# Adding the causal mask to attention scores: on TensorE into PSUM, or on VectorE in place

### What is the reference?

```
scores = jnp.einsum('bqhd,bkhd->bhqk', q, k) * DH ** (-0.5)
causal = jnp.tril(jnp.ones((s, s), dtype=bool))
scores = jnp.where(causal, scores, jnp.finfo(scores.dtype).min)
attn = jax.nn.softmax(scores, axis=-1)
out = jnp.einsum('bhqk,bkhd->bqhd', attn, v)
```

### What does the change do?

TensorE no longer multiplies the identity by the mask ahead of the diagonal block's score product. VectorE waits for the scores, adds the mask to the diagonal bank in place, waits for that sum, and then takes the minimum.

```diff
@@ scores(m)
         for kb in range(nb):
             k0 = 1024 * c + 512 * kb
-            diagonal = 2 * c + kb == g
-            if diagonal:
-                TE.matmul(ps[:, 2 * (m % 2) + kb, :], eye[:], mask[:], start=True, stop=False)
             i = TE.matmul(ps[:, 2 * (m % 2) + kb, :], qz[:, h, 128 * g:128 * (g + 1)],
-                          kvt[:, G, 0, k0:k0 + 512], start=not diagonal, stop=True)
+                          kvt[:, G, 0, k0:k0 + 512], start=True, stop=True)
         i.then_inc(s_mm, 1)
@@ minima(m)
         VE.wait_ge(s_mm, m + 1)
+        if c == pl.unit[u][1] // 2:
+            bank = ps[:, 2 * (m % 2) + nb - 1, :]
+            VE.tensor_tensor(bank, bank, mask[:], op=OP.add).then_inc(mk, 1)
+            VE.wait_ge(mk, 2 * u + m % 2 + 1)
         VE.tensor_reduce(n1, sm, axis=AX, op=OP.min).then_inc(mn, 1)
```

More of the change, by code:

```diff
@@ L194, in build_program @@
     wq_in = [sem(f"wq_in{i}") for i in range(4)]
-    s_mm, mn, ex, nm_ok, f_ok, pd, ls, comb, sc, pv_mm, z_cp = (
-        sem(n) for n in ("s_mm", "mn", "ex", "nm_ok", "f_ok", "pd", "ls", "comb", "sc",
+    mk, s_mm, mn, ex, nm_ok, f_ok, pd, ls, comb, sc, pv_mm, z_cp = (
+        sem(n) for n in ("mk", "s_mm", "mn", "ex", "nm_ok", "f_ok", "pd", "ls", "comb", "sc",
                          "pv_mm", "z_cp"))
```

### What does the profiler show before the change?

How to read it: one execution, slowest core, us unless ns; L and a number is a source line. 1 busy time by engine, 2 the same in 40 slices (tenths; PEclk the granted TensorE clock), 3 DMA queues, 4 the chain that set the end, 5 groups by cost and what they waited for, 6 DMA issues and landing times.

```text
span 2427.9 us, 35747 instructions; the slowest of 8 cores (2402.9 to 2427.9 us)
## 1 busy us (share of the span) xinstructions
PE 2304.2 (95%) x10048; PEld 1060.0 (44%) x10048; DVE 1567.1 (65%) x2317; ACT 937.8 (39%) x2037; POOL 634.3 (26%) x226
## 2 busy tenths in 40 slices
PE   8999988999989888779799999999999999999997
PEld 3444434444444444334344444444444444444443
DVE  1232227888778777747667767676676766766666
ACT  0042236666656565521232333323333233332335
POOL 0000000000000001112464445444454444554442
PEclk9999999999999999989899999999999999999999
DMA  9845647889969969993754444444444444444443
GB/s 295 266 102 172 171 110 141 179 171 201 194 143 189 211 144 203 196 232 75 199 187 180 180 157 156 159 179 182 158 156 158 176 182 162 157 157 174 183 163 139
DMA packets 441727, 421.22 MB, mean 173 GB/s; under 512 B 377536, under 2 KB 377792, under 8 KB 410176
## 3 DMA queue, kind: packets, MB, share of 16 engines
q1 hardware_dynamic: 407408, 335.55, 47.8%
q10 hardware_dynamic: 34128, 83.38, 13.2%
HBM read 319.23 MB, written 8.39 MB: 135 GB/s over the span
## 4 chain that ended last, share of the span: by engine, by line
PE 78%; DVE 7%; issue 4%; DMA 4%; SPq 3%; ACT 2%; ACTq 0%; DVEq 0%
PE ps L1032 32%; PE ps L979 17%; PE ps L403 9%; PE ps L477 6%; PE ps L393 5%; PE ps L717 4%; DVE nst L505 4%; DMA pt<-pr 3%; SPq L699 3%; PE ps L461 3%; PE ps L442 2%; DVE pr L548 2%; ACT pr L578 1%; PE ps L441 1%; ACT jnk L1096 1%
## 5 line engine op out<-in xcount | busy, mean ns | idle before, releaser
L1032 PE MATMUL ps<-yT,lw 128*128 128x512 f16 x3584 | 846.6, 380 | 14.4 <-DMA yT<-ylast 8.8
L1229 POOL TENSOR_TENSOR lw<-fst,fst 128x1024 f16<-128x1024 f32 x192 | 568.4, 2988 | 607.1 <-PE ps L1032 581.2
L1032 PEld LDWEIGHTS ps<-yT,lw 128*128 128x128 f16 x3584 | 350.7, 98 | 441.8 <-issue 22.4
L979 PE MATMUL ps<-wd,gated 128*128 128x512 f16 x2048 | 511.5, 379 | 2.7 <-DVE gated L1122 1.8
L505 DVE TENSOR_REDUCE nst<-ps 128x1 f32<-128x1024 f32 (+1 forms) x320 | 356.1, 1114 | 140.0 <-PE ps L442 138.8
L578 ACT ACTIVATE pr<-ps,nst 128x1024 f16<-128x1024 f32 (+1 forms) x320 | 329.2, 1029 | 290.9 <-DVE nst L505 286.6
L1135 DVE SCALAR_TENSOR_TENSOR f<-ps,f 128x512 f32<-128x512 f32 x480 | 330.5, 689 | 162.2 <-PE ps L979 151.9
L477 PE MATMUL ps<-wqh,xqr 128*128 128x512 f32 x768 | 394.6, 607 | 4.5 <-DMA xqr<-xqt 4.5
L979 PEld LDWEIGHTS ps<-wd,gated 128*128 128x128 f16 x2048 | 199.7, 98 | 246.2 <-issue 6.6
L681 POOL CAST wo<-wost 128x2048 f16<-128x2048 f32 x16 | 30.5, 1911 | 1028.5 <-DMA wost<-wo 997.7
L403 PE MATMUL ps<-wkv,x 128*128 128x512 f16 x1024 | 221.2, 379 | 0.0
(11 more groups left out here) (91 smaller groups left out, 1583.7 us busy)
## 6 DMA issues: line engine op xcount, KB each, us to landing
fst<-wg SPq DMA_DIRECT2D x64, 1024.0 KB, 6.5
fst<-wd SPq DMA_DIRECT2D x64, 1024.0 KB, 8.6
fst<-wu SPq DMA_DIRECT2D x62, 1024.0 KB, 6.5
xqr<-xqt ACTq DMA_DIRECT2D x96, 256.0 KB, 3.6
stg<-xT ACTq DMA_DIRECT2D x20, 1024.0 KB, 6.5
wost<-wo ACTq DMA_DIRECT2D x64, 256.0 KB, 5.5
stg<-xT SPq DMA_DIRECT2D x12, 1024.0 KB, 11.3
wqh<-wq ACTq DMA_DIRECT2D x48, 256.0 KB, 4.6
```

The source lines that it names most:

```text
L979: i = TE.matmul(ps[:, 4 + n % 4, :], gatedT[4 * (e % 2) + j][:, c0:c0 + 128], w[:, j, :], start=(j == 0), stop=(j == 3))
L1032: mm = TE.matmul(ps[:, bank, :], w_of(n, i)[:, c, :], yT[Y_OF[i]][:, c, :], start=(first and c == 0), stop=(c == 7), skip_group_check=not ...
L1229: GP.tensor_tensor(flat(w_of(n, i)), x, y, op=op).then_inc(l_g, 1)
```

### What were the times without the change?

| what | before |
|---|---|
| time, median of 3 runs (lowest, highest) | 2440.01 us (2426.75, 2725.34) |
| profiled execution: its time, its span | 2428.97 us, 2427.9 us |
| spans of the 8 cores in it | 2402.9 to 2427.9 us |
| busy share of the span: TensorE, VectorE, ScalarE, GpSimd | 95%, 65%, 39%, 26% |
| scores: first and last product | 340.7 and 1057.3 us |
| mean granted clock of TensorE, slowest core | 0.986 |

### What happened to the run time?

The kernel now needs 1.1% more time.

| what | before | after |
|---|---|---|
| median of all runs | 2433.38 us (4 runs) | 2448.06 us (4 runs) |
| ratio to before, 95% interval | | 1.0109 [1.0056, 1.0163] |
| same kernel in a second comparison | 2414.88 us | 2446.63 us, 1.0128 [1.0100, 1.0156] |
| first to last score product, median of the 8 cores | 700.0 us | 725.5 us |

The kernel became about 1.1% slower, 26 us, and nearly all of it lies in attention, whose stretch from the first to the last score product grew by 25.5 us. The ratios, and the single times and clocks given for the experiments, leave out executions in which the cores of a die ran at a markedly lower clock (such as one of 2725.34 us of the kernel before), while the medians of the table hold all of them.

What follows compares the result with a forecast made beforehand. It held that no engine is full in attention and that TensorE and VectorE share the loop of scores, minimum and exponential. From 2440 us, 52 us of exposed additions less 28 us returned by TensorE gave 2464 us, range 2428 to 2505 us.

Steps and rivals of the forecast that it cites:

- two terms: In attention: 52 us of VectorE's additions exposed, against 28 us that TensorE gives back, about 24 us longer.
- the loop through the exponential: In attention: scores, minimum, exponential and the scores two steps later, shared by TensorE and VectorE; all added VectorE time lies there.
- The step that failed: TensorE in attention: dropping 128 mask products at 0.22 us each takes away 28 us of work, returned in full.
- The second term: VectorE between scores and exponential: 128 additions of about 0.8 us, 101 us in all, somewhat over half exposed, 52 us.
- The rival: Attention: TensorE is the true limit, VectorE's 139 us of waiting absorb the additions, 28 us return, 2412 us; no separate chance.

### Why was the prediction right, with two terms that offset each other?

**The main cause.** The kernel became slower because VectorE's addition stands in the loop of scores, minimum, exponential and next scores, and its length is only partly hidden. With the mask products kept and the addition put in front of the minimum alone, the kernel took 1.0147 times as long, 35 us, the whole loss. With a VectorE operation of about that length (767 ns against 692) behind the minimum it was 1.0060, and with the addition cut to 64 columns attention took 6 us longer than with neither product nor addition, where the full addition takes 27 to 29 us longer.

**Direction and size.** The prediction was 2464 us, 24 us or 1.0% above the 2440 us it started from, within 2% as the likeliest outcome, and a range of 2428 to 2505 us. Measured were 2448.06 us against 2433.38 us, by the ratio 1.1%, about 26 us. The direction holds, and the size of the sum.

**What it read rightly.** It held that the addition would take 0.689 us by the nearest row and 0.8 us with its hand-over; measured were 0.692 us, and 0.10 us until the minimum. It held that VectorE's busy time would rise from 551 us to about 640 us in attention; on the same core and windows it rose to 629.8 us. It put the cost at the loop through the exponential, and there it is: TensorE's waits for exponentials on core 3 grew from 45.5 to 91.1 us.

**The step that failed.** It let the 128 dropped mask products return their full 28 us. Dropped alone they returned nothing that shows: 2411 and 2414 us against 2410 to 2418 us, and a stretch of 698.9 against 700.0 us. In company of the addition they were worth 4 to 9 us (35 us longer with the products kept, 31 and 26 us by the two measurements without them), less than the intervals resolve. On the median core TensorE's busy time fell by 16 us and not by 28. Waits for transposed probabilities took 12 us and those for exponentials 4 us, and that adds up to the 16. For the missing 12 us the granted clock is the likely place for the larger part, an estimate: read in windows of 10 us over attention, it stood at the lower level of 1.2 GHz for 25 us before and for 45 us without the products (means of the eight cores), and 20 us more there cost up to 10 us of work at 2.4 GHz. That part is argued from the windows and wasn't isolated, and why the waits for the transposes grew stays open.

**The second term, off the other way.** It took somewhat over half of the 101 us of additions to be exposed, 52 us. Measured were 26 to 35 us, a quarter to a third: 35 us with the products kept, and 26 and 31 us by the two measurements of the change itself, whose dropped products return nothing or little. So 52 - 28 stood for 35 less the 4 to 9 us that the products may return. The sum came out near because both terms were too large, and that is luck and not reading.

**The rival.** The other side was that TensorE at 94.6% busy is the true limit and VectorE's 139 us of waiting take the additions in, for 2412 us. Neither half holds: VectorE's waits for scores did shrink, from 120.0 to 46.5 us on the median core, but about 20 us of the loss came from the place of the addition, which no idle time elsewhere takes in, and the 28 us did not return.

**Two places for one sum.** The Trainium skill ("PSUM — Partial Sum Buffer", section "The four PSUM rules") says of a value other than 0 that a sum in PSUM is to start from: put it through TensorE as an identity product, or add it after the sum has been taken out of PSUM. The kernel before does the first, and the kernel after is close to the second, but adds in place. The runs price them here: 0.22 us of a pipelined TensorE against 0.8 us in front of a waiting exponential. The Trainium skill ("VectorE: DVE Perf Modes", section "The perf-mode tier table (the rule you actually need)") holds a `tensor_tensor` with a PSUM operand to its slowest mode, 1×, for which its 2293 ns for 2048 elements give an estimate of at most 1.12 ns an element. The rows agree: the additions of 512 and of 64 columns differ by (692 - 226) / (512 - 64) = 1.04 ns for each further column.

### What carries over to other kernels?

A short product that TensorE issues back to back can be the cheapest place for a mask, even on the engine that looks fullest. Price an added operation by where it stands: about the same time of VectorE cost 35 us between scores and exponential and 15 us behind the minimum. And do not book removed work of the busiest engine at its full length in a stage where it also waits: drop it alone and see, since here 28 us of it were worth nothing that showed.

### What did the runs show of the hardware?

TensorE's price was not symmetric around the same state: 28 us of products more cost 18 us [12, 23], and 28 us less saved nothing within the 8 us by which the times of the kernel before scatter.

The granted clock went with the mask products. On the mean of the eight cores, over the whole execution, it was 0.9874 to 0.9906 in every execution of the kernels that issue them (once or twice, with an added operation or without), and at most 0.9861 in every one of the kernels that do not (0.9852 and 0.9856 with the products dropped alone). In attention, TensorE stood at the lower level for 18 to 32 us with them and for 42 to 45 us without (means of the eight cores, read in windows of 10 us; the profiled execution of the first measurement after is left out here, as its core 0 was granted 0.81 from 400 to 500 us, between the two levels).

How full TensorE is over the whole stretch does not explain it. Core 5 of the kernel with product and addition both, and of the one with neither, over their stretches:

```profile
340.70:1070.30 729.60, 632.55 (x2596) 301.52 (x2595) 632.66 (x1065) 423.90 (x1042) 30.47 (x16) 0.98 0.88 179
```

```profile
340.60:1038.30 697.70, 609.73 (x2468) 293.99 (x2467) 544.68 (x940) 424.15 (x1044) 28.86 (x16) 0.97 0.93 186
```

TensorE is busy for 86.7% of the first and 87.4% of the second, and yet the first has the higher clock (27 against 45 us at the lower level, means of the eight cores). So part of what removed work gives came back as slower work, but which property of the removed products held the clock up stays open.
